# Scan inputs: one joint projection for C, B and step, sums of squares from the token rows, and a single copy of the turned rows

### Which function is being tuned?

```python
xr, gate = jnp.split(x @ W_in.T, 2, axis=-1)
xr = xr + t_emb[:, None, :]
xc = silu(conv4(xr) + b_conv)                     # causal, four taps per channel
mu, var = xc.mean(-1, keepdims=True), xc.var(-1, keepdims=True)
xn = (xc - mu) / jnp.sqrt(var + 1e-05) * ln_g + ln_b
Bm, Cm, dt = jnp.split(xn @ W_xproj.T, 3, axis=-1)
dt = jnp.tanh(dt @ W_dt.T + b_dt) * 0.01
Ad = 1.0 + dt * -jnp.tanh(A_log)
Bd = Bm * jnp.minimum(jnp.linalg.norm(xn, axis=-1, keepdims=True), 1.0)
# scan over time: h = clip(h * Ad + Bd * xn, -10, 10); y = sum over states of C * h
```

### What does the change do?

One weight tile of 80 columns holds C at columns 0 to 15, B at 32 to 47 and the step at 64 to 79; one product makes all of them as rows of states by tokens. B is then turned back to token rows with a small transpose per batch. The sums of squares are taken on ScalarE from the token rows (a square with a running sum), and no longer as products with a column of ones. The turned rows are copied from PSUM once, into the large tile that the scan phase reads, and the projection reads them there; the slot's own copy and the squares of it are gone.

```diff
@@ -1234,19 +1234,22 @@
         w_inT = sb("w_inT", [D, 2 * DI])
         tembT, taps, chan = sb("tembT", [128, NH, B]), sb("taps", [128, NH, N_TAPS]), sb("chan", [128, NH])
         ln_g, ln_b = sb("ln_g", [S, DI]), sb("ln_b", [S, DI])
-        w_B, w_Cdt = sb("w_B", [128, NH, N_STATE]), sb("w_Cdt", [128, NH, 48])
-        w_dtT = sb("w_dtT", [48, 48])
+
+        C_AT, B_AT, DT_AT = (slice(q, q + N_STATE) for q in (0, 32, 64))
+        PROJ = 80
+        w_proj = sb("w_proj", [128, NH, PROJ])
+        w_dtT = sb("w_dtT", [PROJ, 48])
         state_cols = sb("state_cols", [N_STATE, 2])
         a_tanh, a_step = sb("a_tanh", [N_STATE, 1]), sb("a_step", [N_STATE, 1])
-        ones_col, minus_half, plus_half = sb("ones_col", [128, 1]), sb("minus_half3", [S, EB]), sb("plus_half3", [S, EB])
+        minus_half, plus_half = sb("minus_half3", [S, EB]), sb("plus_half3", [S, EB])
         xr = per("xr", [128, NH, EB, PAD + S])
         conv = per("conv", [128, NH, EB, S])
         stats, mv, veps, rstd = per("st3", [S, EB, 6]), per("mv3", [S, EB, 2]), per("veps3", [S, EB]), per("rstd3", [S, EB])
         xn = per("xn", [S, EB, DI])
-        xng, sq = per("xng", [128, NH, ET]), per("sq", [128, NH, ET])
+        sq, sums = per("sq", [S, EB, DI]), per("sums", [S, EB])
         norm2, norm = per("norm2", [S, EB]), per("norm", [S, EB])
         bd = per("bd", [S, EB, N_STATE])
-        cdt = per("cdt", [48, ET])
+        proj = per("proj", [PROJ, ET])
         ad = per("ad", [N_STATE, ET])
 
         loads = [(w_inT[:, :], a["w_inT"]), (tembT[:, :, :], a["condT"].rearrange("(h p) b -> p h b", p=128)),
...
@@ -1254,10 +1257,10 @@
                  (chan[:, :], a["b_conv"].rearrange("(h p) -> p h", p=128)),
                  (ln_g[:, :], a["ln_g"].rearrange("(o c) -> o c", o=1).partition_broadcast(S)),
                  (ln_b[:, :], a["ln_b"].rearrange("(o c) -> o c", o=1).partition_broadcast(S)),
-                 (w_B[:, :, :], a["w_xpT"][:, 0:16].rearrange("(h p) s -> p h s", p=128)),
-                 (w_Cdt[:, :, 0:16], a["w_xpT"][:, 16:32].rearrange("(h p) s -> p h s", p=128)),
-                 (w_Cdt[:, :, 32:48], a["w_xpT"][:, 32:48].rearrange("(h p) s -> p h s", p=128)),
-                 (w_dtT[32:48, 0:N_STATE], a["w_dtT"]), (state_cols[:, :], a["state_cols"])]
+                 (w_proj[:, :, B_AT], a["w_xpT"][:, 0:16].rearrange("(h p) s -> p h s", p=128)),
+                 (w_proj[:, :, C_AT], a["w_xpT"][:, 16:32].rearrange("(h p) s -> p h s", p=128)),
+                 (w_proj[:, :, DT_AT], a["w_xpT"][:, 32:48].rearrange("(h p) s -> p h s", p=128)),
+                 (w_dtT[DT_AT, 0:N_STATE], a["w_dtT"]), (state_cols[:, :], a["state_cols"])]
         cleared, loaded, filled, a_tanh_ok, a_step_ok = signals.take_all("cleared loaded filled a_tanh_ok a_step_ok")
 
         xn_sent, bd_sent, c_sent, ad_sent = signals.take_all("xn_sent bd_sent c_sent ad_sent", NS)
...
@@ -1318,9 +1320,9 @@
                         first = (i * NS + s) * EB
                         sp.wait_ge(bd_ok[s], n)
                         sp.dma_start(K["bd_d"][bass.ds(first, EB), :, :].rearrange("b t s -> t b s"), bd[s][:, :, :]).then_inc(bd_sent[s], 16)
-                        sp.wait_ge(cdt_ok[s], n)
+                        sp.wait_ge(proj_ok[s], n)
                         sp.dma_start(K["c_d"][bass.ds(first, EB), :, :].rearrange("b s t -> s b t"),
-                                     cdt[s][0:N_STATE, :].rearrange("s (b t) -> s b t", b=EB)).then_inc(c_sent[s], 16)
+                                     proj[s][C_AT, :].rearrange("s (b t) -> s b t", b=EB)).then_inc(c_sent[s], 16)
                         sp.wait_ge(ad_ok[s], n)
                         sp.dma_start(K["ad_d"][bass.ds(first, EB), :, :].rearrange("b s t -> s b t"),
                                      ad[s][:, :].rearrange("s (b t) -> s b t", b=EB)).then_inc(ad_sent[s], 16)
...
@@ -1374,7 +1376,8 @@
                                 mm = pe.transpose(PS[:, X[s], at:at + 128], conv[s][:, h, b, :], ident[:, :])
                         mm.then_inc(xc_tok_raw[s], 1)
 
-                def project(n, pair):
+                def project(i, pair):
+                    n = i + 1
                     for s in pair:
                         pe.wait_ge(xn_ok[s], n)
                         pe.wait_ge(gate_ok[s], n)
...
@@ -1383,22 +1386,16 @@
                                 mm = pe.transpose(PS[:, Y[s], (h * EB + b) * S:(h * EB + b + 1) * S], xn[s][:, b, h * 128:(h + 1) * 128], ident[:, :])
                         mm.then_inc(xnT_raw[s], 1)
                     for s in pair:
-                        pe.wait_ge(sq_ok[s], n)
+                        pe.wait_ge(xnT_ok[s], n)
                         for h in range(NH):
-                            mm = pe.matmul(PS[0:48, X[s], 0:ET], w_Cdt[:, h, :], xng[s][:, h, :], start=(h == 0), stop=(h == 1))
-                        mm.then_inc(cdt_raw[s], 1)
+                            mm = pe.matmul(PS[0:PROJ, X[s], 0:ET], w_proj[:, h, :], xnT[:, h, bass.ds((i * NS + s) * ET, ET)], start=(h == 0), stop=(h == 1))
+                        mm.then_inc(proj_raw[s], 1)
+                    for s in pair:
+                        pe.wait_ge(proj_ok[s], n)
+                        pe.matmul(PS[0:48, X[s], ET:2 * ET], w_dtT[DT_AT, :], proj[s][DT_AT, :], start=True, stop=True).then_inc(dt_raw[s], 1)
                         for b in range(EB):
-                            for h in range(NH):
-                                pe.matmul(PS[:, Y[s], b * 16:(b + 1) * 16], xng[s][:, h, b * S:(b + 1) * S], w_B[:, h, :],
-                                          start=(h == 0), stop=(h == 1))
-                            for h in range(NH):
-                                mm = pe.matmul(PS[:, Y[s], 64 + b:65 + b], sq[s][:, h, b * S:(b + 1) * S], ones_col[:, :],
-                                               start=(h == 0), stop=(h == 1))
+                            mm = pe.transpose(PS[:, Y[s], b * 16:(b + 1) * 16], proj[s][B_AT, b * S:(b + 1) * S], ident[B_AT, B_AT])
                         mm.then_inc(b_raw[s], 1)
-                    for s in pair:
-                        pe.wait_ge(xnT_ok[s], n)
-                        pe.wait_ge(cdt_ok[s], n)
-                        pe.matmul(PS[0:48, X[s], ET:2 * ET], w_dtT[32:48, :], cdt[s][32:48, :], start=True, stop=True).then_inc(dt_raw[s], 1)
 
                 def needs_free(i):
                     return not isinstance(i, int)
...
@@ -1406,16 +1403,16 @@
                 first(0, EARLY)
                 first(0, LATE)
                 turn_conv(1, EARLY)
-                project(1, EARLY)
+                project(0, EARLY)
                 with pe.Fori(1, TURNS) as i:
                     turn_conv(i, LATE)
                     first(i, EARLY)
-                    project(i, LATE)
+                    project(i - 1, LATE)
                     turn_conv(i + 1, EARLY)
                     first(i, LATE)
-                    project(i + 1, EARLY)
+                    project(i, EARLY)
                 turn_conv(TURNS, LATE)
-                project(TURNS, LATE)
+                project(TURNS - 1, LATE)
 
             @block.scalar
             def _(act):
...
@@ -1435,17 +1432,18 @@
                     n = i + 1
                     for s in pair:
                         act.wait_ge(xnT_raw[s], n)
-                        act.activation(xng[s][:, :, :], PS[:, Y[s], :].rearrange("p (h t) -> p h t", h=NH), ACT.Copy).then_inc(xng_ok[s], 1)
                         act.activation(xnT[:, :, bass.ds((i * NS + s) * ET, ET)], PS[:, Y[s], :].rearrange("p (h t) -> p h t", h=NH),
                                        ACT.Copy).then_inc(xnT_ok[s], 1)
-                        act.wait_ge(xng_ok[s], n)
-                        act.activation(sq[s][:, :, :], xng[s][:, :, :], ACT.Square).then_inc(sq_ok[s], 1)
+                    for s in pair:
+                        for b in range(EB):
+                            ins = act.activation(sq[s][:, b, :], xn[s][:, b, :], ACT.Square, accum_out=sums[s][:, b:b + 1])
+                        ins.then_inc(sq_ok[s], 1)
 
                 def steps(n, pair):
                     for s in pair:
                         act.wait_ge(c_sent[s], 16 * n)
-                        act.wait_ge(cdt_raw[s], n)
-                        act.activation(cdt[s][:, :], PS[0:48, X[s], 0:ET], ACT.Copy).then_inc(cdt_ok[s], 1)
+                        act.wait_ge(proj_raw[s], n)
+                        act.activation(proj[s][:, :], PS[0:PROJ, X[s], 0:ET], ACT.Copy).then_inc(proj_ok[s], 1)
                     for s in pair:
                         act.wait_ge(ad_sent[s], 16 * n)
                         act.wait_ge(dt_raw[s], n)
...
@@ -1517,9 +1515,10 @@
 
                 def finish(n, pair):
                     for s in pair:
+                        dve.wait_ge(sq_ok[s], n)
+                        dve.tensor_scalar(norm2[s][:, :], sums[s][:, :], 1.0, None, ALU.min).then_inc(norm2_ok[s], 1)
```

(12 more changed lines are left out.)

### What does the profiler show before the change?

How to read it: one execution, slowest core, us unless ns; L and a number is a source line. 1 busy time by engine, 2 the same in 40 slices (tenths; PEclk the granted TensorE clock), 3 DMA queues, 4 the chain that set the end, 5 groups by cost and what they waited for, 6 DMA issues and landing times. The chain is left out here.

```text
span 1814.9 us, 31879 instructions
## 1 busy us (share of the span) xinstructions
PE 1451.3 (80%) x9832; PEld 1062.4 (59%) x9832; DVE 1260.5 (69%) x3241; ACT 720.2 (40%) x2323; POOL 802.1 (44%) x938
## 2 busy tenths in 40 slices
PE   4777877778578899999857886399999997884995
PEld 3666666666446566666635664255555555663774
DVE  3887878878557788888736664588898885443554
ACT  1343443434356677777722332112221111332442
POOL 0442424424312121222113334689999982464663
PEclk8998999989889999999975666699999998897998
DMA  5000000000299930000000111422222203011334
GB/s 172 1 0 0 0 0 0 0 0 0 62 208 204 204 53 0 0 0 0 1 14 26 28 29 39 99 50 49 49 49 49 49 0 96 24 44 49 93 84 153
DMA packets 113859, 89.89 MB, mean 50 GB/s; under 512 B 15078, under 2 KB 105066, under 8 KB 111490
## 3 DMA queue, kind: packets, MB, share of 16 engines
q1 hardware_dynamic: 109250, 80.61, 20.3%
q0 software_dynamic: 4544, 8.47, 1.4%
HBM read 43.63 MB, written 46.33 MB: 50 GB/s over the span
## 5 line engine op out<-in xcount | busy, mean ns | idle before, releaser
L1751 PE MATMUL PS<-x3T,c_diag 128*64 128x256 f32 x1024 | 249.7, 387 | 0.0
L1832 DVE SCALAR_TENSOR_TENSOR grown<-x3T,decay_now,PS 128x256 f32<-128x256 f32 x512 | 211.9, 476 | 42.1 <-PE PS L1736 33.4
L428 POOL TENSOR_TENSOR scored<-lifted,is_type 128x512 f32<-128x512 f32 x64 | 81.4, 1272 | 300.6 <-ACT lifted L362 300.6
L1751 PEld LDWEIGHTS PS<-x3T,c_diag 128*64 128x64 f32 x1024 | 130.5, 137 | 78.4 <-issue 1.4
L1665 POOL TENSOR_TENSOR bd_diag<-bd_part,same_batch 128x512 fp32r<-128x512 f32 x128 | 157.6, 1266 | 1.3
L939 ACT ACTIVATE weight<-PS,head_nmax 128x128 f32<-128x128 f32 x512 | 145.2, 385 | 19.2 <-DVE head_nmax L1072 19.2
L1736 PE MATMUL PS<-x_part,bd_diag 128*128 128x256 f32 x512 | 95.8, 310 | 36.1 <-POOL bd_diag L1665 35.1
L369 ACT ACTIVATE prob<-logit,neg_max 128x128 f32<-128x128 f32 x128 | 50.0, 392 | 175.3 <-DVE neg_max L482 175.3
L303 PE MATMUL PS<-ident,ac 128*128 128x128 f32 x512 | 72.8, 294 | 58.3 <-ACT v_tok L354 58.3
L1736 PEld LDWEIGHTS PS<-x_part,bd_diag 128*128 128x128 f32 x512 | 69.9, 192 | 80.9 <-issue 55.2
L1783 ACT ACTIVATE x_part<-x_in 128x2048 fp32r<-128x2048 f32 x16 | 30.6, 1911 | 214.6 <-PE PS L1736 195.7
(11 more groups left out here) (343 smaller groups left out, 3735.2 us busy)
## 6 DMA issues: line engine op xcount, KB each, us to landing
rows_d<-no_row SPq DMA_DIRECT2D x7, 3640.0 KB, 43.9
x_in<-xn_d SPq DMA_DIRECT2D x64, 256.0 KB, 4.0
xnT<-rows_d SPq DMA_DIRECT2D x78, 65.0 KB, 1.8
xn_d<-xn SPq DMA_DIRECT2D x16, 256.0 KB, 2.2
gateT<-y_d SPq DMA_DIRECT2D x16, 256.0 KB, 5.5
rows_d<-no_row SPq DMA_DIRECT2D x1, 3705.0 KB, 43.3
xT<-in_xT SPq DMA_DIRECT2D x1, 2048.0 KB, 8.8
mask<-in_mask SPq DMA_DIRECT2D x1, 2048.0 KB, 18.0
```

Source lines behind the costliest of these rows:

```text
L428: pool.tensor_tensor(scored[s][:, :, 0:2, :], lifted[s][:, :, :, :], is_type[s][:, :, 0:2, :], ALU.mult)\
L1751: mm = pe.matmul(PS[0:WIDE, 4 + 2 * k + g // 2, (g % 2) * DI:(g % 2 + 1) * DI], c_diag[k][:, at:at + WIDE], state[j % RING][:, g, :], star ...
L1832: ins = dve.scalar_tensor_tensor(out=grown[:, g, :], in0=state[(j - 1) % RING][:, g, :], scalar=decay_now[k][:, g, tt:tt + 1], in1=PS[:, 2 ...
```

### How fast was the old version?

| what | value |
|---|---|
| time, median of 3 | 1818.86 us |
| profiled execution | 1816.65 us, span 1814.9 us |
| TensorE matmuls, share of the span | 80% |
| VectorE, share of the span | 69% |
| the phase of the change (its first product to its last step values) | 939.6 to 1127.3 us |
| granted clock in the stretch 939 to 1131 us | 0.57 to 0.77 of full |

### What happened to the run time?

Run time went down by 1.5%.

The changed kernel takes 1788.24 us (median of 4 runs, 1787.52 to 1792.35), the kernel before in the same comparison 1817.38 us: a ratio of 0.9852, 95% interval 0.9813 to 0.9892.

The account below looks back on a forecast made before the run. A loop of in-order engines bounds the phase, costing the gap from convolution to step product. Half-turns give 17.5 us, the last 2 to 3: 20 us, less a good third for the clock: 1806 us, range 1796 to 1817.

Parts of the forecast that it names:

- The main cause: Gap from last convolution step to step product: B and sums-of-squares products fill TensorE, 6.6 us in a low-clock half-turn.
- the idle time before the sums: In the phase, VectorE stands idle 44.6 us until the sums of squares arrive from TensorE.
- the deduction for the clock: Good third off the 20 us: input products at about 8 us make VectorE wait up to 3.5 us more each half-turn.
- The sum at the clocks of before: Gain at present clocks: 17.5 us from seven steady half-turns plus 2 to 3 us from the last, 20 us.
- Four long gaps: Four of seven steady half-turns have a gap near 6.6 us; each gives back about 4.4 us.
- What must follow the convolution: After the change, one silu and one copy between convolution and step product, about 1.2 us.
- The small transposes: Four small transposes behind the step products add about 1 us, estimated from 333 ns for the small B products.
- The last half-turn: End of the phase, where the tail is bare: gives 2 to 3 us.
- The strongest counter-case: Lower clock in all seven steady half-turns, loss 3.5 us each (24.5 us), about 1823 us; slower had chance 0.07.

### Why the forecast had the direction and the place right and the size wrong

**The main cause, forecast and confirmed.** The scan inputs are made in half-turns, one pair of slots in each, and seven of them, the steady ones, lie between the first and the last normalize. In each, TensorE runs its products in program order. The products for B and for the sums of squares stood ahead of the step product (the one with the step matrix), and the turn of the other pair's convolved rows stood behind it, so VectorE could not start its next normalize. The gap from the end of the convolution to the step product fell from 31.6 to 6.9 us over the seven, and the whole phase from 187.7 to 161.4 us. With stand-in products of the same shapes put back at that place, read by nobody, and ScalarE left as changed, the phase took 180.9 us and the kernel 1815.74 us, a ratio to the kernel before of 0.9987 where the whole change has 0.9852. The phase is the better measure of the two, as it started 12.4 us later in that profile, in code that is the same.

**A second wait at the same place.** VectorE's own program puts the finish of the projected pair, which needs the sums, B and the step values, ahead of the next normalize. The forecast named the idle time before the sums, 44.6 us, but held the next normalize to wait for the turn alone. Both waits end behind the same TensorE products, and no run separated them.

**Not ScalarE.** With the second copy of the turned rows put back in the changed kernel the phase took 160.6 us, against 161.4 us with one copy. The copy was removed from an engine that was waiting: with both copies in, ScalarE stood idle 1.05 us before the silu.

**The step that failed: the deduction for the clock.** The forecast worked out a gain of 20 us at the clocks of before and took off about 7 us, down to 1806 us. Its chain was less TensorE work, more waiting, a lower clock, and input products (the first products of a pair's next turn) that take 8 us and hold VectorE up by as much as 3.5 us a half-turn. That less work lowers the clock was the author's assumption; no run had shown it. That an input product takes twice as long at half the clock is in the trace of the kernel before, in those that open the phase (instructions of L1364, 940.2 to 944.37 us and 946 to 949 us: duration ns min/median/max, first and last start; then the two stretches as windows of the same line: busy and count of PE and PEld, the clock, DMA share and GB/s):

```profile
L1364 PE MATMUL PS<-x3T,w_inT x11: 634/634/763, 939.6 to 944.0; 128*128 128x256 f32 x11
L1364 PE MATMUL PS<-x3T,w_inT x16: 379/379/379, 945.6 to 948.9; 128*128 128x256 f32 x16
```

```profile
940.10:944.38 4.28, 4.28 (x11) 3.37 (x10) 0.50 0.00 0
945.19:949.05 3.86, 3.86 (x19) 3.41 (x18) 1.00 0.00 0
```

At 0.50 they start 0.44 us apart (4.4 us for ten steps), at 1.00 0.22 us apart (3.3 us for fifteen). Sixteen at 0.50 would take about 7 us, an estimate from the 0.44 us, so the 8 us were somewhat high: the 16 products of 4.16 us in the earlier trace rows ran at a mean clock of 0.87 (1025.98 to 1030.14 us), not of 1.00.

None of the loss came. In the changed kernel the steady input products took 4.2 to 5.6 us, against 4.1 to 5.7 us before. VectorE's stretch from its statistics to the end of the convolution, in which that delay would show, was 100.0 us over seven half-turns against 100.1 us before. Such a delay exists but is small at these durations: in the changed kernel the three half-turns whose input products took 5.0 to 5.6 us had stretches of 14.4 us, and the others of 14.2 us. What input products of 8 us would cost stays open: no steady ones took that long, and the one half-turn of the changed kernel that stood at 0.50 held none. The granted clock of the phase did not fall, it rose from 0.66 to 0.71 on average (windows over the whole phase, before and then changed; each has its bounds and length, busy time and count of PE, PEld, DVE, ACT and POOL, then the clock, DMA share and GB/s):

```profile
939.57:1127.27 187.70, 151.38 (x608) 111.92 (x608) 116.59 (x320) 59.90 (x129) 62.62 (x64) 0.66 0.09 26
```

```profile
938.12:1099.55 161.43, 107.76 (x384) 72.88 (x384) 114.34 (x320) 55.96 (x161) 62.36 (x64) 0.71 0.11 31
```

In these two rows TensorE's busy share of the phase fell from 81% (151.38 of 187.70 us) to 67% (107.76 of 161.43 us) and the mean clock rose, against what the forecast assumed. That the smaller amount of work raised it is not shown: with the stand-in products put back TensorE was busy for 79% of the phase (143.10 of 181.00 us), and the mean clock was 0.70.

The gap itself no longer hangs on the clock, for after the change the joint products (those that make C, B and step at once) end before the convolution at either level: in the half-turn of 0.50 before, the gap was 6.6 us, and in the changed kernel's own half-turn of 0.50 it was 0.98 us, with the joint products done at 965.80 us and the convolution at 966.44 us; in the one of 0.77 they were done at 1002.12 us and the convolution at 1003.48 us.

**The sum at the clocks of before: right terms, some mis-sized.** The sum had a saving for each gap and one for the last half-turn. Four long gaps of about 6.6 us were assumed; three were 6.6 us and the fourth 5.4 us. What must follow the convolution, one silu and one copy, was put at 1.2 us and measured 0.98 us. The small transposes behind the step products were put at 1 us a half-turn; the step stretch grew from 3.02 to 3.57 us on average, 0.55 us. Together the seven half-turns were to give 17.5 us and gave 21.0 us. The last half-turn, where nothing else hides the products, was to give 2 to 3 us and gave 5.1 us. So 20 us should have been 26 us. Without the deduction the forecast's own 20 us would have given 1799 us, nearer to the measured 1788.24 us and still too small a gain.

**The strongest counter-case** was a lower clock in all seven half-turns and 1823 us. It did not occur: one of the seven stood at 0.50, one at 0.68 and five at 0.77 or 0.78.

**How the parts add.** With the sums of squares alone moved to ScalarE the kernel took 1800.75 us, the phase was 18.5 us shorter than before and the seven gaps came to 15.3 us. With the joint projection alone it took 1804.77 us, the phase was 20.3 us shorter and the gaps came to 9.5 us. With both the phase was 26.3 us shorter, and the gaps came to 6.9 us. The parts overlap, because a gap cannot become shorter than what else stands in it, here one silu and one copy on ScalarE, about 1 us.

**What stays open.** The stand-in products brought back 19.5 of the 26.3 us of the phase, and in the gaps 11.6 of 24.8 us. In that run only one steady half-turn stood at 0.51, and only that one had a long gap (5.8 us); the other six stood at 0.75 or 0.77 with gaps of 2.7 or 1.0 us. In the kernel before three with gaps of 6.6 us stood at 0.50, 0.64 and 0.64. By these rows the size of the gain hangs on how long the clock stays low in the kernel before, and each kernel has one profiled execution here. What decides in which half-turns it stays low was not tried.

### What carries over to other kernels?

In a loop of in-order engines, measure the gap from the end of the longest engine's work to the first product that the next round needs, and look at what its engine executes in between: work there that nobody waits for at once can hold the next round up (the gap was 5.8 us with the stand-ins at a clock of 0.51 and 0.98 us without them at 0.50), and work elsewhere can cost nothing, as the second copy did here (160.6 us for the phase, against 161.4 us). Count the saving only down to the next thing that the gap waits for, as two cures of one gap need not add (here 16.4 and 22.1 us of the gaps alone, 24.8 us together). Charge a clock penalty only where a stretch is exposed: here the joint products ended 0.64 us before the convolution even at 0.50, and the gap was 0.98 us in all seven half-turns, at 0.50 as at 0.78.

### What did the runs show that was not expected?

The phase had a higher mean clock with less work in it, 0.71 against 0.66. Half-turns of the kernel before with a long gap stood at 0.50 to 0.65, the one with 3.7 us at 0.74, and those with a short one at 0.77 and 0.78 (windows by half-turn):

```profile
953.90:977.70 23.80, 16.70 (x61) 11.83 (x61) 15.10 (x40) 6.04 (x12) 7.87 (x8) 0.50 0.08 24
977.70:1001.50 23.80, 20.14 (x78) 14.94 (x77) 15.09 (x40) 7.36 (x16) 7.85 (x8) 0.64 0.10 27
...
1046.20:1064.80 18.60, 16.55 (x79) 12.36 (x78) 14.08 (x40) 7.25 (x16) 7.81 (x8) 0.78 0.12 34
```

In the changed kernel five of seven stood at 0.77 or 0.78 (the same view):

```profile
952.20:971.20 19.00, 10.29 (x34) 6.02 (x33) 14.83 (x40) 5.51 (x16) 7.82 (x8) 0.50 0.09 30
971.20:989.30 18.10, 12.92 (x50) 8.85 (x50) 14.62 (x40) 6.83 (x20) 7.84 (x8) 0.78 0.12 35
...
1008.10:1027.30 19.20, 13.57 (x49) 8.81 (x48) 14.54 (x40) 6.82 (x20) 7.76 (x8) 0.68 0.11 32
```

The sums of squares are not cheap on ScalarE either. A square with a running sum took 404 ns, and the read of the accumulator behind it, 190 ns, overlaps the squares (timeline of the changed kernel, 989 to 1010 us):

```profile
1000.03 0.41 ACT L1439 ACTIVATE sq<-xn 128x256 f32<-128x256 f32 x1
...
1000.34 0.19 ACT L1439 ACTIVATION_READ_ACCUMULATOR sq<-xn 128x1 f32 x1
1000.43 0.40 ACT L1439 ACTIVATE sq<-xn 128x256 f32<-128x256 f32 x1
```

Without the overlaps the squares and reads hold ScalarE for 13.5 us of the phase, against 10.1 us for the squares that they replaced. In the changed kernel this costs no time in the gaps, which are at 0.98 us. And the weights of B came free: four products with 48 columns of weights took 1.94 us in the half-turn of the kernel before at 0.50, and four with 80 columns took 1.91 and 1.97 us in the half-turn at 0.51 of the run with the stand-in products.
